# The first group's keys projected before its tokens are turned, and its parts made in the order keys, queries

## The edit

In the first opening step ScalarE copies the first group's context before it takes the turned tokens, VectorE splits the second key-weight and its context half before it normalises the tokens, and TensorE projects the keys before it turns the tokens. The key parts are made and stored in that step, ahead of the query parts; the query parts' last piece and their stores come at the head of the second opening step. `nth_part` gives the count of a part in the new order for the first group. Later groups keep their order.

```diff
@@ -457,6 +457,10 @@
             eng.wait_ge(bank_free[1][c], use(1, "output", last_group) + 1)
+        def nth_part(g, n):
+            return 4 * g.n + ((n + 2) % 4 if g.start == 0 else n) + 1
         flat = "p a b -> p (a b)"
@@ -512,7 +516,7 @@
                     for n in pieces:
-                        wait_apart(sp, parts_done, 4 * g.n + n + 1)
+                        wait_apart(sp, parts_done, nth_part(g, n))
                         side, m = n // 2, n % 2
@@ -570,7 +574,7 @@
                     if value:
-                        store_parts(value, (2, 3))
+                        store_parts(value, (2, 3) if value.start else (0, 1))
                     if maxima and attend:
@@ -600,7 +604,7 @@
                             wait_apart(sp, stack_in[g.start % 2][half], 16 * STACK_DMAS * round_of(g))
-                        store_parts(g, (0, 1))
+                        store_parts(g, (0, 1) if g.start else (2, 3))
                     if maxima and maxima.start == 0:
@@ -648,7 +652,7 @@
                     for n in pieces:
-                        wait_apart(pool, part2_done, 4 * g.n + n + 1)
+                        wait_apart(pool, part2_done, nth_part(g, n))
                         nc.gpsimd.tensor_tensor(part(n, 2), rest[:, n % 2], part(n, 1), ALU.subtract)\
@@ -683,7 +687,7 @@
                     if keys_ahead:
-                        third_parts(value, (2, 3))
+                        third_parts(value, (2, 3) if maxima else (0, 1))
                     if project and not value:
@@ -709,7 +713,7 @@
                             norm_rstd(pool, 1)
-                        third_parts(project, (0, 1))
+                        third_parts(project, (0, 1) if project.start else (2, 3))
                         if project.start == 1:
@@ -761,6 +765,12 @@
                     nc.scalar.activation(attn_parts(butterfly)[0][:, c, :], PAIR_BANK[c], ACT.Copy).then_inc(a_high, 1)
+                def take_ctx(g):
+                    act.wait_ge(ctx_in, 16 * (g.n + 1))
+                    for c in range(2):
+                        nc.scalar.activation(ch[:, c], ctx_raw[:, c], ACT.Copy).then_inc(ctx_high, 1)
                 def take_values(g, c):
@@ -837,9 +847,9 @@
                             take_heads(attend, i // 2 - 1)
-                        if value and i < 2:
+                        if value and value.start and i < 2:
                             first_part(value, 2 + i)
-                        if value and 2 <= i < 4:
+                        if value and value.start and 2 <= i < 4:
                             second_part(value, i)
@@ -850,6 +860,8 @@
                         take_heads(attend, GB - 1)
+                    if project and project.start == 0:
+                        take_ctx(project)
                     if project:
@@ -872,13 +884,15 @@
                             attn_high(butterfly, attend, c)
-                    if project:
-
-                        act.wait_ge(ctx_in, 16 * (project.n + 1))
-                        for c in range(2):
-                            nc.scalar.activation(ch[:, c], ctx_raw[:, c], ACT.Copy).then_inc(ctx_high, 1)
-                        if project.start == 0:
-                            take_weights((2, 3))
+                    if project and project.start:
+                        take_ctx(project)
+                    if project and project.start == 0:
+                        for n in (2, 3):
+                            first_part(project, n)
+                        take_weights((2,))
+                        for n in (2, 3):
+                            second_part(project, n)
+                        take_weights((3,))
                     if butterfly == "up blocks":
@@ -945,8 +959,8 @@
                 def make_rest(g, n):
-                    dve.wait_ge(part1_done, 4 * g.n + n + 1)
-                    wait(dve, parts_done, 4 * g.n + n - 1)
+                    dve.wait_ge(part1_done, nth_part(g, n))
+                    wait(dve, parts_done, nth_part(g, n) - 2)
                     src = SLOT[0][:, n, :] if n < 2 else PAIR_BANK[n - 2]
@@ -1002,6 +1016,12 @@
                         nc.vector.tensor_tensor(xg, SLOT[1][:, c, :], xg, ALU.add).then_inc(bank_free[1][c], 1)
+                def split_ctx(g):
+                    dve.wait_ge(ctx_high, 2 * g.n + 2)
+                    nc.vector.tensor_tensor(cl[:, 1], ctx_raw[:, 1], ch[:, 1].bitcast(F32), ALU.subtract)\
+                        .then_inc(ctx_split[1], 1)
                 def split_weight(w):
@@ -1032,7 +1052,7 @@
                     if keys_ahead:
-                        for n in (2, 3):
+                        for n in (2, 3) if maxima else ():
                             make_rest(value, n)
@@ -1046,6 +1066,8 @@
                         if project and not value and i == 1:
+                            split_weight(1)
+                            split_ctx(project)
                             norm_apply(dve, project.n, project.n)
@@ -1082,8 +1104,6 @@
                     if project:
-                        if project.start == 0:
-                            split_weight(1)
                         for c in range(2):
@@ -1103,10 +1123,11 @@
                     if project:
-                        dve.wait_ge(ctx_high, 2 * project.n + 2)
-                        nc.vector.tensor_tensor(cl[:, 1], ctx_raw[:, 1], ch[:, 1].bitcast(F32), ALU.subtract)\
-                            .then_inc(ctx_split[1], 1)
+                        if project.start:
+                            split_ctx(project)
                         if project.start == 0:
+                            for n in (2, 3):
+                                make_rest(project, n)
                             dve.wait_ge(x_in[1], 16)
@@ -1358,8 +1379,10 @@
                             score_half(*max_use(maxima, i), maxima, i, SCORE_ROWS, False, with_masks)
-                        if value and i < 2 and not keys_ahead:
+                        if value and value.start and i < 2 and not keys_ahead:
                             keys(value, i)
+                        if project and project.start == 0 and i < 2:
+                            keys(project, i)
                         if butterfly == "up blocks" and i == 2 * GB + 1:
```

## What the kernel has to compute

```python
x = x + _L0_xattn_ref(_layernorm(x), ctx_1024, ctx_1024, W_q, W_k, W_v, W_o, pos_q, pos_k, mask)
x = x + _L0_ffn_ref(_layernorm(x), W_exp, b_exp, up_weights, up_bias, down_weights, W_con, b_con, down_bias)
# in _L0_xattn_ref:
Q = (query @ W_q.T).reshape(b, q_len, NUM_HEADS, HEAD_DIM).transpose(0, 2, 1, 3)
K = (keys @ W_k.T).reshape(b, k_len, NUM_HEADS, HEAD_DIM).transpose(0, 2, 1, 3)
scores = jnp.einsum('bhqd,bhkd->bhqk', Q, K) * scale + bias
e = jnp.exp(scores - m)
attn = e / (1.0 + jnp.sum(e, axis=-1, keepdims=True))
```

## The kernel as it stood

| what | value |
|---|---|
| time, median of 3 | 492.18 us (491.37 to 492.66) |
| the profiled execution's own time | 492.46 us |
| span of the profile | 490.7 us |
| granted TensorE clock, mean | 0.988 |
| PE busy | 455.4 us, 93% |
| DVE busy | 317.1 us, 65% |
| ACT busy | 279.8 us, 57% |
| POOL busy | 185.2 us, 38% |

### Its profile

The page is one execution under the profiler, slowest core; times in us unless marked ns, Lnnn a source line. Parts: engine busy times, 40 slices in busy tenths (PEclk is TensorE's granted clock), DMA queues, the critical chain, the costliest instruction groups (busy, mean ns, idle before and its releaser), DMA issues.

```text
span 490.7 us, 11099 instructions
## 1 busy us (share of the span) xinstructions
PE 455.4 (93%) x4244; PEld 379.4 (77%) x4244; DVE 317.1 (65%) x648; ACT 279.8 (57%) x533; POOL 185.2 (38%) x323
## 2 busy tenths in 40 slices
PE   7693999999999999998978989999999999999995
PEld 3552766878878787886856768989898989898994
DVE  4886678786887968769497676454545453535342
ACT  3451276587776877666478875444535353545441
POOL 3526135277675867744058512030303030303010
PEclk9989799999999999999999999999999999999999
DMA  8988897989769495878920000010101010100101
GB/s 278 300 246 195 257 257 247 262 253 218 204 191 237 144 231 150 206 182 292 240 51 7 2 1 1 1 44 1 43 1 44 0 44 0 44 13 31 41 5 45
DMA packets 28935, 61.48 MB, mean 125 GB/s; under 512 B 5091, under 2 KB 22243, under 8 KB 25315
## 3 DMA queue, kind: packets, MB, share of 16 engines
q1 hardware_dynamic: 28722, 60.74, 44.7%
q10 hardware_dynamic: 162, 0.04, 0.1%
HBM read 42.80 MB, written 17.56 MB: 123 GB/s over the span
## 4 chain that ended last, share of the span: by engine, by line
PE 70%; DMA 9%; DVE 8%; POOL 4%; SPq 4%; ACT 2%; issue 2%; DVEq 0%; POOLq 0%
PE psum L1455 19%; PE psum L1436 18%; PE psum L1243 14%; PE psum L1184 6%; PE psum L1199 4%; SPq L543 2%; DMA part_scr<-project_mem 2%; DVE neg_max L926 2%; DMA project_mem<-in_down_factors 2%; DMA attend_mem<-max_rows 2%; PE psum L1220 2%; PE psum L1209 2%; POOL project_mem L678 2%; DMA attend_mem<-pos_scr 1%; PE psum L1271 1%
## 5 line engine op out<-in xcount | busy, mean ns | idle before, releaser
L1130 DVE TENSOR_TENSOR attend_mem<-odd_stack_mem,attend_mem 128x512 fp32r<-128x512 f32 x64 | 50.7, 795 | 78.1 <-ACT attend_mem L902 78.1
L1455 PEld LDWEIGHTS psum<-attend_mem,attend_mem 128*128 128x128 f32 x768 | 97.6, 191 | 4.2 <-issue 0.5
L1455 PE MATMUL psum<-attend_mem,attend_mem 128*128 128x256 f32 x768 | 100.0, 283 | 0.1
L1436 PE MATMUL psum<-project_mem,value_mem 128*128 128x512 f32 x384 | 98.1, 396 | 1.4 <-DVE project_mem L387 1.4
L901 ACT ACTIVATE odd_stack_mem<-psum,hid_bias 128x512 f32<-128x512 f32 x64 | 44.0, 687 | 96.9 <-PE psum L1436 95.0
L926 DVE TENSOR_REDUCE neg_max<-psum 128x4 f32<-128x512 f32 x128 | 81.8, 682 | 16.6 <-PE psum L1184 15.9
L1436 PEld LDWEIGHTS psum<-project_mem,value_mem 128*128 128x128 f32 x384 | 68.7, 188 | 14.8 <-DVE project_mem L387 1.6
L719 POOL TENSOR_TENSOR odd_stack_mem<-x_all,bias_sum 128x1024 f32<-128x1024 f32 x8 | 19.4, 2430 | 150.8 <-DMA out_x<-odd_stack_mem 133.7
L743 ACT ACTIVATE exps_mem<-psum 128x512 f32<-128x512 f32 x128 | 68.8, 592 | 7.6 <-PE psum L1184 7.6
L1184 PE MATMUL psum<-attend_mem,attend_mem 102*128 102x128 bf16 (+1 forms) x512 | 44.2, 225 | 3.7 <-DVE project_mem L951 1.1
L652 POOL TENSOR_TENSOR project_mem<-project_mem,project_mem 128x512 bf16<-128x512 f32 x32 | 36.9, 1164 | 25.2 <-ACT project_mem L788 25.2
(11 more groups left out here) (116 smaller groups left out, 732.6 us busy)
## 6 DMA issues: line engine op xcount, KB each, us to landing
part_scr<-project_mem SPq DMA_DIRECT2D x32, 384.0 KB, 5.2
attend_mem<-part_scr SPq DMA_DIRECT2D x16, 384.0 KB
odd_stack_mem<-part_scr SPq DMA_DIRECT2D x16, 384.0 KB
x_all<-in_x SPq DMA_DIRECT2D x8, 512.0 KB, 6.8
project_mem<-in_ctx_t SPq DMA_DIRECT2D x8, 512.0 KB, 7.4
attend_mem<-part_scr SPq DMA_DIRECT2D x16, 256.0 KB
odd_stack_mem<-part_scr SPq DMA_DIRECT2D x16, 256.0 KB
out_x<-odd_stack_mem SPq DMA_DIRECT2D x8, 512.0 KB, 2.9
```

What stands on the lines that cost most here:

```text
L1130: nc.vector.tensor_tensor(gl[:, buf], gf[:, buf], gh[:, buf].bitcast(F32), ALU.subtract)\
L1436: last = nc.tensor.matmul(HB[c % HID_BUFS], w[:, k, cols], t[:, k, :], start=(n == 0), stop=(n == 5))
L1455: last = nc.tensor.matmul(Y[b // 2][:, (b % 2) * DM:(b % 2 + 1) * DM], t[:, c % HID_BUFS, tok], w[:, c, :], start=(c == 0 and i == 0 and b ...
```

## Expected

The prediction took one chain of latencies to bound the kernel until its first scores. The store's 7.0 us and the position split's 8 to 9, less 1.5 slack, were taken together as 7.5 us: 499.7 us, range 496.5 to 503.5.

## On the chip

Run time went up by 1.5%.

The kernel became slower: 499.74 us, median of 4 runs (499.18 to 501.16), against 492.38 us before in the same comparison (4 runs). The ratio is 1.0151, with a 95% interval of 1.0118 to 1.0184, that is 7.4 us of 492.4. The profiled execution took 501.16 us; it was the longest of the four, so its span (499.4 us against 490.7) shows a little more than the medians do. The stages at the start are read better from their own rows.

What follows compares the result with a forecast made beforehand.

Steps and rivals of the forecast that it cites:

- The keys start at 16.4 us: First opening step, TensorE: keys wait for both halves of the split context and start at about 16.4 us, not 14.83.
- The idling costs clock; the keys take 4 us: TensorE after 7 us without work: two keys take 4 us, not 2.93 at full clock; tokens turned from 20.4.
- The first query store at 29.6 us, 7.0 later than the third store before: Third part-store, now the first queries' half: issued at about 29.6 us with the keys' part operations, against 22.55.
- The landing takes 5.50 us: Third part-store, last wait before the first stacks load: lands 5.50 us after issue, taken from the kernel before.
- The position split slips by 8 to 9 us, of which 1.5 is old slack: VectorE's position split, behind query rests and second normalisation: 8 to 9 us later, some 1.5 us being old slack.
- Nothing later gives it back: After the first stacks: their delay of 7.5 us stays to the end, with nothing seen later that recovers it.

## Afterwards

### Why the prediction held, and where steps of it did not

The prediction was 499.7 us, from 496.5 to 503.5; measured were 499.74 us. The mechanism, keys that wait for their context and hold up all behind them, was the forecast one. That the sum agrees to the tenth is luck: two steps came out more than 1 us later than forecast, and shorter landings and slack made up for it.

**Main cause.** In its first 50 us the kernel is bound by waits of one engine for another, and the change lengthened them at their start. Moving the keys' projection ahead put them in front of the tokens on TensorE, but their input was not ready: GpSimd's half of the context split stood behind its wait for the normalised tokens and a 1.80 us clearing, and VectorE now normalised only after its own split. The keys began at 15.97 us, TensorE stood idle for 6.64 us before them, and the tokens were turned at 20.56 instead of 9.28 us. With the projection, the context copy and the splits put back and the new part order kept, the ratio to the kernel before fell from 1.0151 to 1.0039: 5.5 of the 7.4 us are the early projection and what was moved for it, 1.9 the part order.

**The keys start at 16.4 us** (forecast), not earlier than before: they started at 15.97. VectorE's split took 0.69 us, where 0.7 to 1.4 was allowed. The normalised tokens were there at 12.83, where 13.3 was forecast. With GpSimd splitting its half ahead of its wait and its clearing, the keys began at 11.72 us and the ratio was 1.0080, 3.5 us less.

**The idling costs clock; the keys take 4 us** (forecast): they took 4.75, at a granted clock of 0.63 over 16 to 21 us. With TensorE kept busy by 30 more filler products until the keys, they took 3.05 us at 1.00 and the ratio was 1.0112, 1.9 us less. The forecast size was short by 0.75 us; with the keys 0.4 us earlier than forecast, the tokens were turned at 20.56 for 20.4. The Trainium skill, "TensorE: Matmul & The Clock Gate", section "HAM oscillation — how this bites in real kernels", tells of the same pattern: a wait ahead of TensorE lets its clock be throttled, and the next products start slowly. The Trainium skill, on the same page, section "What's actually happening", has 1.2 GHz for the throttled clock and 2.4 for the full one. The trace agrees with a factor of about two: six 512-column products took 2.76 us after idling and 1.46 us without it in the kernel before.

**The first query store at 29.6 us, 7.0 later than the third store before**: this step failed. It went out at 31.34, 8.8 us later. The forecast took the old 8.7 us from normalised tokens to the store and added half a microsecond for the keys' parts. It overlooked a wait that the part order makes: the query remainder (what its first bf16 part leaves, made by VectorE) reuses the buffer of the first key remainder, so it needs the keys' third part, and GpSimd made that only after the second group's reciprocal deviation, which waits for that group's statistics. The remainder waited 2.68 us. With the third parts ahead of the reciprocal the wait was gone and the ratio was 1.0093, 2.9 us less. With the part order alone, the same move took the loss from 0.39% to 0.11%; these two intervals overlap, but the first stacks' load went from 30.38 us to 28.06, against 28.11 before the change.

**The landing takes 5.50 us**, carried over from the row of the kernel before: it took 4.45 (31.34 to 35.79). This error of about 1 us has the other sign, and so the load of the first stacks was issued 7.7 us late, where this path had 7.0.

**The position split slips by 8 to 9 us, of which 1.5 is old slack**: this step failed too. The split ended 10.2 us later (40.61 for 30.39). The wait for the third part stood on VectorE ahead of it: with the third parts ahead of the reciprocal the split ended at 36.91. The old slack was 1.5 us as said, so the position store was issued 8.7 us later (40.65 for 31.91), where the forecast makes 6.5 to 7.5, and it was this store and no longer the stacks' loads that the first scores waited for. From that store's issue to the load behind it went 4.41 us (40.65 to 45.06), where it had been 5.44 (31.91 to 37.35), and so the first scores came 7.5 us later, the number forecast, by errors that cancel.

**Nothing later gives it back**: right in size, as the second group's stacks were loaded 6.9 us later (60.38 for 53.46) and the medians differ by 7.4 us. But some slack did open. The chain that ended last ran not through the first stacks but through VectorE's and GpSimd's work for the second group, and that came 10.2 us later (last third parts from 49.74 for 39.52). Before the change these parts were ready by 41.79 us and their stores began only at 43.12, behind other transfers in the queue; now they began at 50.71, only 7.6 us later, and the loads behind them came the 6.9 us late.

What the three causes cost together is shown by taking all three away. With GpSimd's context split ahead of its wait, the keys' third parts ahead of the reciprocal and TensorE kept busy until the keys, all in one kernel, the ratio was 1.0003 with an interval of 0.9975 to 1.0031. Their single gains, 3.5, 2.9 and 1.9 us, sum to 8.3 us for a loss of 7.4; the excess lies within their intervals. Not tried: the early projection with only VectorE's order put back, so the share of the later normalisation by itself stays open.

### What to carry to other kernels

Moving a product earlier on its engine helps only as far as its inputs are ready: follow each input through the program order of the engine that makes it, since a wait placed for another purpose holds back all that stands behind it. When a product goes in front of others, what counts is when those others now start; here the tokens lost 11.3 us, and the keys themselves began 1.1 us later (15.97 for 14.83). A new order of buffers' use makes new waits of its own: look at who frees the buffer and what stands ahead of that instruction. And a sum that comes out right does not show that its terms did: check each against its own row.

### What the hardware showed beyond expectation

After 3.11 us of idling ahead of the keys they were still slow: twelve products took 4.45 us, against 3.13 us when TensorE was kept busy until they started, and 4.75 us after 6.64 us of idling. VectorE's context split took 0.69 us alone and 1.34 to 1.37 us with GpSimd's split of the other half at the same time (both halves together: 9.80 to 11.62 us in the kernel with GpSimd's split first, hardly less than 0.69 and 1.26 us one after the other). The landing of the third part store was not fixed: 5.50 us before the change, 4.45 us after it, 2.6 us with the third parts ahead of the reciprocal.
